# Next group's first attention head begun inside the second attention, with two reorderings beside it

**Profile.** The page is one execution under the profiler, slowest core; times in us unless marked ns, Lnnn a source line. Parts: engine busy times, 40 slices in busy tenths (PEclk is TensorE's granted clock), DMA queues, the critical chain, the costliest instruction groups (busy, mean ns, idle before and its releaser), DMA issues.

```text
span 2404.7 us, 39753 instructions
## 1 busy us (share of the span) xinstructions
PE 1926.3 (80%) x14136; PEld 1370.9 (57%) x14136; DVE 1677.4 (70%) x4073; ACT 1108.3 (46%) x3152; POOL 845.2 (35%) x775
## 2 busy tenths in 40 slices
PE   2786598878896798778887889689878889775698
PEld 1465357645684467645674568446764568563355
DVE  8895895669846894679566983779476965613355
ACT  2462265435652465346643565246533664232243
POOL 0552463226521561327321651246232742111000
PEclk7997799889996999899997999799988999687799
DMA  4000011302040012101040203001220104061000
GB/s 138 3 1 10 13 58 33 98 10 71 1 126 14 17 55 92 48 11 61 6 125 10 71 1 121 19 15 57 74 66 10 62 6 124 4 227 43 9 14 23
DMA packets 72747, 117.09 MB, mean 49 GB/s; under 512 B 7822, under 2 KB 46870, under 8 KB 72038
## 3 DMA queue, kind: packets, MB, share of 16 engines
q1 hardware_dynamic: 67014, 101.42, 13.1%
q0 software_dynamic: 5536, 13.12, 1.8%
HBM read 95.18 MB, written 18.81 MB: 47 GB/s over the span
## 4 chain that ended last, share of the span: by engine, by line
DVE 38%; PE 36%; issue 12%; POOL 6%; ACT 5%; DMA 2%; SPq 1%; DVEq 0%; POOLq 0%; ACTq 0%
PE bank L1391 33%; DVE work L513 11%; DVE bank L522 5%; DVE work L531 3%; DVE work L511 3%; ACT work L984 3%; POOL hid L1299 2%; DVE max L826 2%; PE bank L1395 2%; POOL work L1279 1%; ACT act_row L984 1%; POOL work L1274 1%; DMA y_sorted<-y_quad 1%; DVE acc L732 1%; DMA hid<-y_sorted,slot_id 1%
## 5 line engine op out<-in xcount | busy, mean ns | idle before, releaser
L1391 PEld LDWEIGHTS bank<-work 128*128 128x128 f32 (+2 forms) x5152 | 391.6, 203 | 185.1 <-issue 183.8
L1391 PE MATMUL bank<-work 128*128 128x128 f32 (+2 forms) x5152 | 423.3, 312 | 68.5 <-DVE max L826 41.5
L984 ACT ACTIVATE work<-bank 128x512 f32<-128x512 f32 (+1 forms) x560 | 246.8, 517 | 320.5 <-PE bank L1391 265.2
L513 DVE TENSOR_TENSOR work<-bank,table_space 64x512 f32<-64x512 f32 x512 | 352.2, 688 | 6.8
L1267 POOL TENSOR_TENSOR work<-work 128x512 f32<-128x512 f32 x128 | 163.4, 1276 | 354.4 <-DVE work L513 254.0
L984 ACT ACTIVATE work<-work 128x512 f32<-128x512 f32 (+1 forms) x338 | 196.6, 618 | 140.2 <-DVE work L601 72.2
L984 ACT ACTIVATE work<-work,negmax 128x128 f32<-128x128 f32 x512 | 199.1, 390 | 100.2 <-DVE negmax L533 100.2
L1274 POOL TENSOR_TENSOR work<-sb_ident,nrm 128x512 f32<-128x512 f32 x128 | 133.0, 1039 | 272.4 <-ACT nrm L984 272.4
L1391 PE MATMUL bank<-work,table_space 128*128 128x512 f32 x256 | 140.4, 630 | 89.9 <-DVE negmax L533 59.4
L984 ACT ACTIVATE hid<-bank,w_ring 128x128 f32<-128x128 f32 x480 | 136.0, 369 | 147.1 <-PE bank L1391 147.0
L511 DVE TENSOR_TENSOR work<-bank,table_space 128x512 f32<-128x512 f32 x256 | 173.9, 679 | 29.5 <-POOL work L1279 18.4
(11 more groups left out here) (292 smaller groups left out, 3338.7 us busy)
## 6 DMA issues: line engine op xcount, KB each, us to landing
w_ring<-in_w_routed SPq DMA_DIRECT2D x120, 514.0 KB, 4.6
x_quad<-x_sorted SPq DMA_DIRECT2D x24, 256.0 KB, 2.9
y_sorted<-y_quad SPq DMA_DIRECT2D x24, 256.0 KB, 4.4
x_T<-in_x_T POOLq DMA_DIRECT2D x9, 256.0 KB, 3.0
x_row<-in_x_row POOLq DMA_DIRECT2D x9, 256.0 KB, 4.0
ctx_T<-in_ctx_T SPq DMA_DIRECT2D x8, 256.0 KB, 2.7
work<-in_ctx_row SPq DMA_DIRECT2D x8, 256.0 KB, 3.0
out<-act_row SPq DMA_DIRECT2D x8, 256.0 KB, 2.3
```

The source lines that it names most:

```text
L513: last = v.tensor_tensor(rows(wk[i + 1][o]), rows(src[p]), sinT[o, s].unsqueeze(1).broadcast_to([DH0, GB, N]), ALU.mult)
L984: return nc.scalar.activation(o, i, f, **k)
L1391: return nc.tensor.matmul(o, l, r, start=start, stop=stop, skip_group_check=True)
```

**Starting point.**

- median of 3 runs: 2406.09 us (2398.88 to 2407.58)
- profiled execution: 2406.48 us, span 2404.7 us
- mean granted TensorE clock: 0.9
- busy: PE / VectorE / ScalarE / GpSimd: 1926.3 / 1677.4 / 1108.3 / 845.2 us
- chain that ended last: DVE / PE / issue / POOL / ACT: 38 / 36 / 12 / 6 / 5%

**Computes.**

```python
def reference(x, ctx, ...):                       # x, ctx: 32 x 128 x 128, float32
    x = LN(x + attn0(x))        # 16 heads, complex q, k, v of width 64
    x = LN(x + mlstm(x, ctx))   # 8 heads
    x = LN(x + ffn0(x))         # shared MLP + top-2 of 8 experts
    x = LN(x + attn1(x))        # 16 heads of width 8
    x = LN(x + x @ W1.T + mean(ctx, axis=1) @ W2.T + b)
    return LN(x + ffn1(x))      # shared MLP + top-2 of 8 experts

def attn0(x):                                     # per head h
    qr, kr = q * phase, k * phase                 # rotation by position
    s = real(qr @ conj(kr).T)
    maha = max(|q|^2 + E*E*|k|^2 - 2*E*s, 0) / V  # E: decay, V: per-head table
    logits = coef * log1p(maha / nu) - 32 * log(V) + causal
    return concat(softmax(logits) @ v) @ Wo
```

**Patch.** TensorE computes the token ranks after the scores of slice 2 of the second attention instead of after the value product of slice 2, in another bank, and VectorE copies them out at once. TensorE then projects the queries and keys of the next group's head 0 before the value products of slices 2 and 3, and VectorE and GpSimd rotate head 0 there. ScalarE squares head 0 before its slot loop, and takes the tail's inverse root at the head of slot 1. All steps of the tail move one slot later. In every slot the transposes of the norms stand between the two projections instead of behind them, and the tail's mix stands after the transposed probabilities. Six of the group boundaries get the new form (after the second attention of groups 0 to 5).

```diff
-        ring2 = [bank[i] for i in (3, 4, 5, 0, 1, 2)]
+        ring2 = [bank[i] for i in (3, 4, 0, 1, 5, 2)]
...
             def sort_tokens(g, d):
                 dve.wait_ge(ranks, tally(g, d, 1, 1))
...
                 link(v.tensor_scalar(nblk[:], count, 1.0 / N, 0.498, ALU.mult, ALU.add))
+                v.tensor_copy(slot[:], rank_in).then_inc(rank_read, 1)
...
# VectorE
             def heads_and_experts(g, d, heads, experts, tail):
+                begun = 1 if heads and tail else 0
...
-                    between = {0: lambda: tail_out(g, d - 2), 2: lambda: centre_of(norm_t, g, 2, d - 2)}
-                for s in range(H0 + 5):
+                    between = {begun: lambda: tail_out(g, d - 2), begun + 2: lambda: centre_of(norm_t, g, 2, d - 2)}
+                for s in range(begun, H0 + 5):
...
                 if more:
                     router_choice(g, 1)
                     sort_tokens(g, 1)
+                if first_head:
+                    attn0_slot(0, g, 2)
                 dve.wait_ge(o2, g * SLOTS + SLOTS)
...
# ScalarE
+                begun = 1 if heads and tail else 0
+                if begun:
+                    act.wait_ge(o2, g * SLOTS)
+                    square(0, g, d)
                 for s in range(DRAIN):
-                    if tail and s == 1:
-                        norm_tail(g, 1, bank[2], act_row[1], d - 2)
+                    if begun and s == 1:
+                        norm(norm_t, g, 1, ahead=d - 2)
+                    if tail and s == begun + 1:
+                        norm_tail(g, 1, bank[2], act_row[1], d - 2, begun)
                         t_to_T(g, 1, bank[7], d - 2)
...
# GpSimd
+            def first_head(g):
+                pool.wait_ge(o2, g * SLOTS + 3)
+                attn0_slot(0, g, 2)
...
# TensorE, heads_and_experts
-                    if heads and s < H0:
+                    if heads and begun <= s < H0:
                         queries_of(s, g, d)
+                    if heads and 0 <= s - 2 < H0:
+                        norms_of(s - 2, g, d)
+                    if heads and begun <= s < H0:
                         keys_of(s, g, d)
-                    if tail and s == 0:
+                    if tail and s == begun:
                         tail_out(g, d - 2)
-                    if tail and s == 1:
-                        tail_mix(g, d - 2)
...
-                    if heads and 0 <= s - 2 < H0:
-                        norms_of(s - 2, g, d)
...
                     if heads and 0 <= s - 6 < H0:
                         transpose_probs(s - 6, g, d)
+                    if tail and s == begun + 1:
+                        tail_mix(g, d - 2)
                     if heads and 0 <= s - 1 < H0:
                         norm_sums_of(s - 1, g, d)
...
# TensorE, attn1
                 scores2_T(2)
+                if more:
+                    pe.wait_ge(p2, g * H2 + 8)
+                    token_ranks(g, 1)
                 heads2(1)
+                if more:
+                    pe.wait_ge(rank_read, logits_read)
                 scores2_T(3)
+                if first_head:
+                    pe.wait_ge(in_x, (g + 3) * 32)
+                    pe.wait_ge(p2, g * H2 + 12)
+                    queries_of(0, g, 2)
+                    keys_of(0, g, 2)
                 heads2(2)
-                if more:
-                    token_ranks(g, 1)
                 heads2(3)
```

More of the change, by code:

```diff
@@ L682, in sort_tokens @@
                 dve.wait_ge(ranks, tally(g, d, 1, 1))
-                rank_in, count = bank[5][:, 0:GB * E0].rearrange("p (b e) -> p b e", b=GB), bank[5][:, 32:40]
+                rank_in, count = bank[2][:, 0:GB * E0].rearrange("p (b e) -> p b e", b=GB), bank[2][:, 32:40]
                 link(v.tensor_scalar(nblk[:], count, 1.0 / N, 0.498, ALU.mult, ALU.add))
+                v.tensor_copy(slot[:], rank_in).then_inc(rank_read, 1)
+                dve.wait_ge(rank_read, tally(g, d, 1, 1))
                 link(v.tensor_scalar(nblk[:], nblk[:], MAGIC, None, ALU.add))
@@ L694, in sort_tokens @@
                 v.tensor_copy(owner[:], owner_f[:]).then_inc(owners_in, 1)
-                v.scalar_tensor_tensor(slot[:], blk_base[:].unsqueeze(1).broadcast_to([128, GB, E0]), float(N), rank_in,
-                                       ALU.mult, ALU.add).then_inc(rank_read, 1)
-                dve.wait_ge(rank_read, tally(g, d, 1, 1))
+                link(v.scalar_tensor_tensor(slot[:], blk_base[:].unsqueeze(1).broadcast_to([128, GB, E0]), float(N), slot[:],
+                                            ALU.mult, ALU.add))
                 v.tensor_tensor(ex, oh1, slot[:], ALU.mult)
@@ L745, in heads_and_experts @@
                         between[s]()
-                    if tail and s == 0:
+                    if tail and s == begun:
                         centre_of(norm_t, g, 1, d - 2)
-                    if tail and s == 1:
+                    if tail and s == begun + 1:
                         tail_mix(g, d - 2)
-                    if tail and s == 3:
+                    if tail and s == begun + 3:
                         tail_logits(g, d - 2)
@@ L803, in experts_norm, with attn1 @@
                 norm(norm_t, g, 0, acc, act_row[0])
-            def attn1(g, more):
+            def attn1(g, more, first_head):
                 v.tensor_scalar(cbc[:], csum[:].unsqueeze(2).broadcast_to([128, GB, N]), 1.0 / N, None,
@@ L870, in _ @@
             router_softmax(0, 1)
-            attn1(0, True)
+            attn1(0, True, True)
             for g in range(1, G - 1):
@@ L876, in _ @@
                 router_softmax(g, 1)
-                attn1(g, True)
+                attn1(g, True, g + 2 < G)
             restart()
@@ L881, in _ @@
             scale_q2(G - 1)
-            attn1(G - 1, False)
+            attn1(G - 1, False, False)
             tail_out(G - 1, 0)
@@ L1011, in norm, with norm_tail @@
                 fn(n.rstd[:], n.ln[:], ACT.Exp, scale=-0.5).then_inc(n.ready, 1)
-            def norm_tail(g, i, src_bank, dst, d=0):
-                norm(norm_t, g, i, ahead=d)
+            def norm_tail(g, i, src_bank, dst, d=0, rooted=False):
+                if not rooted:
+                    norm(norm_t, g, i, ahead=d)
                 act.wait_ge(centred, tally(g, d, 2, i))
@@ L1024, in t_to_T, with square, attn0_slot @@
                 fn(seq_T[:], src_bank[:], ACT.Copy).then_inc(t_T_sb, 1)
-            def attn0_slot(s, g, d):
+            def square(h, g, d):
+                act.wait_ge(qk_rot, tally(g, d, 2 * H0, 2 * h + 2))
+                fn(wk[8][:], wk[4 + h % 2][:], ACT.Square)
+                fn(wk[9][:], wk[6 + h % 2][:], ACT.Square).then_inc(squares, 1)
+            def attn0_slot(s, g, d, squared=False):
                 n = lambda k: tally(g, d, H0, k)
[L1030 to L1034, removed]
                 if s == H0:
-                    square(s - 1)
+                    square(s - 1, g, d)
                 h = s - 4
@@ L1047, in attn0_slot @@
                     last.then_inc(exped, 1)
-                if 0 <= s - 1 < H0 - 1:
-                    square(s - 1)
+                if 0 <= s - 1 < H0 - 1 and not squared:
+                    square(s - 1, g, d)
                 h = s - 5
@@ L1078, in mask_k2 @@
                 for n in range(SLOTS):
-                    fn(k2[n], bank[1][:], ACT.Copy, scale=slot_mask[:, n:n + 1]).then_inc(k2_masked, 1)
+                    fn(k2[n], bank[5][:], ACT.Copy, scale=slot_mask[:, n:n + 1]).then_inc(k2_masked, 1)
             def attn0_T(g, d):
@@ L1130, in heads_and_experts @@
             def heads_and_experts(g, d, heads, experts, tail):
+                begun = 1 if heads and tail else 0
+                if begun:
+                    act.wait_ge(o2, g * SLOTS)
+                    square(0, g, d)
                 for s in range(DRAIN):
-                    if tail and s == 1:
-                        norm_tail(g, 1, bank[2], act_row[1], d - 2)
+                    if begun and s == 1:
+                        norm(norm_t, g, 1, ahead=d - 2)
+                    if tail and s == begun + 1:
+                        norm_tail(g, 1, bank[2], act_row[1], d - 2, begun)
                         t_to_T(g, 1, bank[7], d - 2)
-                    if tail and s == 2:
+                    if tail and s == begun + 2:
                         norm_tail(g, 2, bank[6], act_row[0], d - 2)
                     if heads:
-                        attn0_slot(s, g, d)
-                    if tail and s == 2:
+                        attn0_slot(s, g, d, begun and s == 1)
+                    if tail and s == begun + 2:
                         t_to_T(g, 2, bank[2], d - 2)
@@ L1339, in heads @@
             def heads(g, d, with_tail, experts=True):
-                for s in range(H0 + 5):
+                begun = 1 if with_tail else 0
+                for s in range(begun, H0 + 5):
                     if experts and s == 3:
@@ L1344, in heads @@
                     attn0_slot(s, g, d)
```

(21 more changed lines are left out.)

**After the run.** New time over old: 0.987, so faster.

The changed kernel takes 2372.16 us (median of 4 runs, 2369.97 to 2375.1), beside 2403.73 us for the kernel before with one run more than in the table above. The ratio is 0.987, with a 95% interval of 0.9846 to 0.9895: faster by 1.3%.

What follows compares the result with a forecast made beforehand. The prediction took VectorE as the limit in the sixteen-head attention, a full slot every 7.58 us. Six group boundaries at 4.1 us each gave about 25 us less: 2381 us, range 2366 to 2396.

Steps and rivals of the forecast that it cites:

- The size of the term: At six group boundaries: the first full slot begins 4 us earlier, 6 x 4.1 = about 25 us in all.
- The delay: Second attention: two projections, about 1 us each on TensorE, precede the last two value products; output and tail about 1.9 us later.
- The three slots: Before the first full slot: three slots remain where four did, 22.7 us at full-slot rate, estimated 24.6 us with tail waits.
- The third head's rotation: On VectorE after the second attention: starts near 793.5, with three slots left before the first full one.
- The hole must be opened first: VectorE's 8.59 us wait before the token sort: earlier token ranking empties it, so sort and about 4.1 us of head work fit.
- The reorderings: Early squares and root, norms between projections: only keep the slots before the first full one near full rate; win nothing within it.
- The forecast's danger: ScalarE and TensorE orders tie head norms to the later tail; three slots stretch to 10 us each, about 2420 us; slower 0.04.

**Why the prediction was right, and what it left out.**

**The main cause.** The change moves the first head's rotation on VectorE, 4.2 us of work (774.60 to 778.82), from behind the second attention, where VectorE had little marked idle time (about 4 us of 37 between the attention's output and the first full slot), into a wait of 8.59 us that VectorE had inside the attention. A boundary between two groups is measured from the end of the attention's first row sums on TensorE to VectorE's first full slot, the first one with work of all stages. With the reorderings the move cuts it from 49.78 to 45.59 us, 4.2 us, at six boundaries: 25.1 of the 31.4 us between the two profiled spans (2404.7 and 2373.3 us). With the head put back behind the attention (and with it the early squares and root, which go by the same switch) the kernel took 2397.85 us and the boundary 49.84 us: none of the boundary's gain is left. There VectorE did not wait for the root's first use, so the root is not what was missed.

**The size of the term.** The forecast was that TensorE, which has no such hole, delays the attention's output by about 1.9 us, that three slots remain where four were, and that the first full slot comes 4.1 us earlier at each of six boundaries, about 25 us in all. Measured: 4.2 us and 25.1 us. The delay was 1.7 us: the output starts 779.58 - 765.19 = 14.39 us after the row sums, before it was 785.04 - 772.33 = 12.71 us. From there to the first full slot it took 31.27 us instead of 37.06, 5.8 us less: 4.2 us are the head's work that is done already, the other 1.6 us are shorter waits. So the gain is as large as the moved work only because the shorter waits happened to pay for the later output. Inside the forecast's sum two guesses were off and nearly cancelled. The three slots were put at 24.6 us, with remaining waits on the tail, and took 22.86 us, with no wait marked. The third head's rotation was put at 793.5 on the clock of the kernel before; counted from the end of the row sums it starts at 787.99 - 765.19 + 772.33 = 795.1, 1.6 us later than forecast; VectorE waited 1.21 us for the second head's projections behind the output, and the forecast had no such wait. That the sum came out to 0.1 us is in part luck; its mechanism held.

**The hole must be opened first.** The forecast said that ranking the tokens earlier empties the hole so that sort and head both fit. This is shown: with the ranks put back late and all else kept the kernel took 2400.89 us, and VectorE waited 8.23 us in front of the sort again, with the head behind it in its order. The Trainium skill says under "Perfetto Trace Analysis", in the part on TensorE's instructions, that ScalarE, VectorE and GpSimd take their instructions strictly in order, and that TensorE at most pulls weight loads ahead. The trace agrees: with the ranks late, the attention's output product started on VectorE at 1044.41, right behind the head's last rotation, although the last thing it needs was there at 1039.51, 4.9 us earlier.

**The reorderings.** The forecast said that they win nothing in a full slot, and only keep the first slots near the full rate. Both hold: a full slot took 7.58 us before and 7.59 us after, and the turned norms and early ranks without the early head left the boundary as it was (49.84 us). But "only" hid their weight. The early head with its ranks, but with norms, squares and root in their old places, took 2395.47 us, a ratio of 0.9984 (0.9968 to 1.0); with the squares and the root early but the norms behind both projections it took 2384.36 us, 0.9938. At the boundary that is 0.3 us, then 1.6 us, and with the turned norms as well 4.2 us. Whoever had measured the early head first, by itself, would have thrown it away. The parts can't be added up: without the head the turned norms and the ranks gave nothing.

**Why they are needed.** VectorE waits for GpSimd's key rotation, and that one stands behind the tile of norms in GpSimd's order. The kernel before had such waits too (1.24 us and 1.02 us at the boundary shown). With the early head and the norms' transposes behind a key projection that itself waits for VectorE (0.86 us), VectorE stood idle for 1.79 us and 1.24 us in two successive slots. With the transposes in front these waits are gone. Without the early head, the turned norms shortened the wait on GpSimd to 0.61 us, but one of 0.82 us on TensorE stood beside it, and the boundary stayed. With the tail's root behind the same norms, VectorE waited 2.07 us for the root. Which of the two, squares or root, does this was read from the trace and not tried apart; nor were they taken back with the norms turned, and the new place of the tail's mix was not tried alone.

**What the forecast left out.** It took 25 us where 31.6 us were measured between the medians at hand (29.1 us against 25 later runs of the kernel before). About 1.7 us come from the first group: it has no tail and no early head, but its slots fill from empty too, and its first full slot came at 90.02 us instead of 91.75. The kernels with the turned norms that lack the early head or the early ranks have the same start, 90.16 and 90.24 us; with the norms' transposes behind both projections it was 91.8 and 93.3 us in two kernels, so the turned norms do it. These two share their code there, so the size is known to a microsecond or two only. Some 4.7 us of the profiled spans' difference lie in stretches that the sum did not speak of: 1.6 us between the last full slots of a group and the second attention's row sums, six groups together, and 3.1 us after the last group's heads. The first of these sums ranged from 671 to 682 us over the six kernels, which share nearly all of that code, and the second from 423 to 432 us, so single profiles can't attribute them to the change. For the same reason times and boundaries of one kernel need not match: the kernel with the norms behind both projections gained 9.3 us at its six boundaries and 16.9 us in the median. The record has one hint. Among the 25 later runs of the kernel before, those with a mean granted TensorE clock of 0.898 to 0.901 took 2403.54 to 2408.76 us, those with 0.904 to 0.906 took 2392.22 to 2401.68 us. The changed kernel's four runs all had 0.904 to 0.906, and beside the eleven of like clock (median 2398.7 us) it is 26.5 us faster, close to the 25.1 and 1.7 us that are accounted for. That the clock makes up the rest is not shown: no run held it fixed, and the kernel with the ranks late was no slower than the kernel before at a lower clock (0.893 to 0.904).

**The forecast's danger.** It was that the fixed orders on ScalarE and TensorE tie the first head's norms to the later tail and stretch the three slots. That danger was real: with norms, squares and root in their old places VectorE waited 2.07 us for the tail's root and the gain was nearly gone (2395.47 us), though the kernel did not become slower.

**What to carry to other kernels.**

Look for a wait on the limiting engine that lies ahead of the stretch where it is the limit, and move the next stretch's first work into it, along with whatever must come first in that engine's own order. Then read each engine's fixed order for an instruction that waits with ready work behind it: a short step that others wait for belongs ahead of one that waits. When a move gains nothing by itself, see where the next wait ends before dropping it; here the early head, its early ranks and the reorderings gained 4.2 us a boundary together, and next to nothing where the head, its ranks or both reorderings were left out.

**What the runs showed of the hardware that was not expected.**

The same eight products of the row sums took 1.91 us at one boundary of the kernel before and 1.07 us at the next. The busy times by stretch show why (stretch, its length, busy times, then the granted TensorE clock as a share of full speed, the DMA share and GB/s):

```profile
770.00:772.50 2.50, 2.50 (x36) 0.96 (x32) 2.12 (x12) 1.94 (x4) 0.00 (x0) 0.57 0.03 7
1034.00:1036.00 2.00, 1.82 (x47) 1.11 (x43) 1.73 (x9) 1.55 (x4) 0.00 (x0) 1.00 0.00 0
```

The granted clock was 0.57 in the first stretch, so mostly at the lower of its two levels (1.2 GHz), and 1.00 in the second (2.4 GHz), in the same place of the program. For this reason the stretch from the router's last step, which VectorE sets, to the first full slot, which TensorE's products delay, took 48.55 us at one boundary and 46.28 us at the next, and the measure had to be taken from the end of the row sums. There the six boundaries of the kernel before agree within 0.03 us and those of the changed kernel within 0.24 us; those of the kernel with the ranks late still differ by 1.4 us.
